# Sparse first feed-forward: routing placed later, shared expert in attention's last slots, constant products in the tile loop, second layer's weights in pieces

## What was changed

- Routing of the first feed-forward: the last four batches are chunks of one batch, and some steps of each chunk stand a slot later or earlier; scatters are dealt to the steps accordingly.
- Shared expert: steps 0 to 5 run in the slots 0 to 4 of attention's last step, steps 6 to 9 after it with the table's products; ScalarE prepares the rows of the next step ahead. Its weights load early.
- Fills: 20 of the 32 are issued by SyncE, 12 by GpSimd after its last scatter.
- Tile loop: ahead of each pair's gate and up products TensorE makes six products of a constant matrix (128 x 128) with a constant of 256 columns, both bfloat16, into a part of the PSUM bank that nobody reads; the experts' numbers are read there too.
- Second attention: the second layer's weights load expert by expert in its steps 1 to 8, where two large loads stood ahead of it; the spreading of the context's values is ScalarE's, not GpSimd's.

```diff
-CHUNKS0 = [(b, b + 1) for b in range(0, B - 2, 2)] + [(B - 2,), (B - 1,)]
+CHUNKS0 = [(b, b + 1) for b in range(0, B - 4, 2)] + [(b,) for b in range(B - 4, B)]
 
...
     f = B + 2
-    put(len(CHUNKS0) - 2, [(f, 6), (f, 7), (f, 7), (f + 1, 0), (f + 1, 0), (f + 1, 1), (f + 1, 1), (f + 1, 2), (f + 1, 2)],
-        (f + 1, 1, "b"))
-    put(len(CHUNKS0) - 1, [(f + 1, 5)] * 7 + [(f + 1, 6)] * 2, (f + 1, 5, "b"))
+    put(len(CHUNKS0) - 2, [(f, 5), (f, 6), (f, 6), (f, 7), (f, 7), (f + 1, 1), (f + 1, 2), (f + 1, 2), (f + 1, 2)], (f + 1, 1, "b"))
+    put(len(CHUNKS0) - 1, [(f + 1, 5)] * 9, (f + 1, 5, "b"))
     return parts, ranks
...
+    if s >= B:
+        return {B: [B - 7, B - 6], B + 1: [B - 5, B - 4], B + 2: [B - 3], B + 3: [B - 2, B - 1]}[s]
     return [s - 7] if alive(s - 7) else []
...
+SHARED_AT = {(B + 3, 0): (0,), (B + 3, 1): (1,), (B + 3, 2): (2,), (B + 3, 3): (3,), (B + 3, 4): (4, 5)}
+SP_FILLS = 20
+BUSY0 = 6
...
                         sp.dma_start(w_gu2[:, :, k, :], w[:, 0:U0 - 1, :].rearrange("p u (r n) -> p (u r) n", r=2)).then_inc(gu0_in, 16)
-                        sp.dma_start(w_sh[k], w[:, U0 - 1, :]).then_inc(gu0_in, 16)
+                        sp.dma_start(w_sh[k], w[:, U0 - 1, :]).then_inc(O.shared_in, 16)
+                    sp.dma_start(wd_sh, t["w_down0"][:, U0 - 1, :]).then_inc(O.shared_in, 16)
...
             sp.wait_ge(G.ends_ready, 1)
-            for e in range(E0):
+            for e in range(SP_FILLS):
                 end = sp.value_load(ends0[0:1, e:e + 1], min_val=0, max_val=E0 * REGION0 - P)
                 sp.dma_start(xs0_dram[bass.ds(end, P), :], zeros[:, 0:ROW0]).then_inc(G.filled, 16)
             sp.wait_ge(G.te_ready, 1)
-            for landed in G.scattered:
-                sp.wait_ge(landed, 8 * K0 * NT)
-            sp.wait_ge(G.filled, 16 * (E0 + 2))
+            sp.wait_ge(G.scattered[0], 8 * K0 * NT + 16 * (E0 - SP_FILLS))
+            sp.wait_ge(G.scattered[1], 8 * K0 * NT)
+            sp.wait_ge(G.filled, 16 * (SP_FILLS + 2))
             for i in range(ST0):
                 row = sp.value_load(row_of0[0:1, i:i + 1], min_val=0, max_val=E0 * REGION0)
...
             sp.wait_ge(G.y_full, ST0 // 2)
-            sp.dma_start(w_gu_s, t["w_gu1"]).then_inc(w1_in, 16)
-            sp.dma_start(w_dn_s, t["w_dn1"]).then_inc(w1_in, 16)
             for s in range(CTX_FIRST, CTX_LAST + 1):
                 if alive(s + 4):
                     sp.wait_ge(G.summed, s + 3)
                     load_rows(s + 4)
+                if 0 <= s - 1 < E1:
+                    sp.dma_start(w_gu_s[:, s - 1, :, :], t["w_gu1"][:, s - 1, :, :]).then_inc(w1_in, 16)
+                    sp.dma_start(w_dn_s[:, s - 1, :, :], t["w_dn1"][:, s - 1, :, :]).then_inc(w1_in, 16)
                 if alive(s - 2):
...
 
+            pool.wait_ge(G.ends_ready, 1)
+            for e in range(SP_FILLS, E0):
+                end = pool.value_load(ends0[0:1, e:e + 1], min_val=0, max_val=E0 * REGION0 - P)
+                pool.dma_start(xs0_dram[bass.ds(end, P), :], zeros[:, 0:ROW0]).then_inc(G.scattered[0], 16)
+
...
+            def shared_step(j):
+
+                def rows(c):
+
+                    at_least(act, G.sh_turned, c)
+                    for k in range(CT):
+                        i = CT * c + k
+                        last = act.activation(sh_xn[:, P * k:P * k + P], X[:, i, :], ACT.Identity, bias=shift_all[:, i:i + 1],
+                                              scale=rstd_all[:, i:i + 1])
+                    last.then_inc(G.sh_xn, 1)
+
+                if j == 0:
+                    rows(0)
+                if j + 1 < NCH:
+                    if j + 1 == NCH - 1:
+                        act.wait_ge(G.shift_ready, B)
+                    rows(j + 1)
+                if 0 < j <= NCH:
+                    act.wait_ge(G.sh_up, j)
+                    at_least(act, G.sh_h, j - 1)
+                    act.activation(sh_s, nat_ps[0][:, :], ACT.Silu).then_inc(G.sh_s, 1)
+                if j < NCH:
+                    act.wait_ge(G.sh_turned, j + 1)
+                    at_least(act, G.sh_up, j)
+                    act.activation(sh_xt, tr_ps[j % 2][:, :], ACT.Copy).then_inc(G.sh_xt, 1)
+
             for s, k in own_slots():
+                if k == 3 and alive(s - 4):
+                    small_rows(s - 4)
                 e, b = own_shared(s, k, "a")
                 if e and e[0] not in "YO" and e != "FK" or e == "YT":
...
-            for j in range(NCH + 2):
+            for j in range(6, NCH + 2):
                 shared_step(j)
...
+                if k == 1 and alive(s - 2):
+
+                    b = s - 2
+                    src = VC[1][:, b, :].rearrange("p (j s d) -> p j s d", s=2, d=D)
+                    at_least(act, A.pv_done, CTX_UNITS * (b - 1))
+                    act.activation(VX[b % 2][0:64, :, 0:D], src[0:64, :, 0, :], ACT.Copy).then_inc(A.vx_ready, 1)
+                    act.activation(VX[b % 2][64:P, :, D + 1:2 * D + 1], src[64:P, :, 1, :], ACT.Copy).then_inc(A.vx_ready, 1)
                 if k == 0 and alive(s - 5):
...
             def shared_step(j):
 
+                if j == 0:
+                    pe.wait_ge(O.shared_in, 48)
+                    for i in range(2):
+                        pe.wait_ge(O.nat_free[i], NJ * B)
+                        pe.wait_ge(O.probs[i], NJ * B)
                 if j < NCH:
...
+                for j in SHARED_AT.get((s, k), ()):
+                    shared_step(j)
+
             pe.wait_ge(O.misc_free, len(OWN_ORDER))
-            pe.wait_ge(gu0_in, 16 * 7)
-            shared_step(0)
+            pe.wait_ge(gu0_in, 16 * 4)
+            shared_step(6)
             pe.wait_ge(G.table_cut, 1)
             pe.transpose(misc[0:E0, 0:P], tiles_f, identf[:, :]).then_inc(G.table_full, 1)
-            shared_step(1)
+            shared_step(7)
             pe.wait_ge(G.table_cut, 2)
             pe.matmul(misc[0:E0, P:2 * P], tri[0:E0, 0:E0], tiles_b, start=True, stop=True).then_inc(G.table_full, 1)
-            shared_step(2)
+            shared_step(8)
             pe.wait_ge(G.table_cut, 3)
             pe.matmul(misc[:, 0:ST0], ones[0:E0, :], marks_b, start=True, stop=True)
             pe.matmul(misc[:, ST0:2 * ST0], ones[0:E0, :], steps_b, start=True, stop=True).then_inc(G.table_full, 1)
-            for j in range(3, NCH + 2):
-                shared_step(j)
+            shared_step(9)
 
...
             es_of = {0: small_experts(0)}
             for p in range(PAIRS0 + 2):
                 if p < PAIRS0:
+                    at_least(pe, G.h_ready, p - 1)
+                    for _ in range(BUSY0):
+                        pe.matmul(nat_ps[p % 2][:, T:2 * T], identb[:, :], mask_nat[:, :, :], start=True, stop=True)
+                    if p + 1 < PAIRS0:
+                        es_of[p + 1] = small_experts(p + 1)
                     pe.wait_ge(G.x_copied, p + 1)
-                    at_least(pe, G.h_ready, p - 1)
                     for k, done in enumerate((G.gate_full, G.up_full)):
                         pe.matmul(nat_ps[p % 2][:, P * k:P * k + P], tile_xt0[:, p % 2, P * k:P * k + P],
                                   w_gu2[:, bass.ds(es_of[p][k], 1), :, :].rearrange("p a v n -> p (a v n)"), start=True, stop=True)                          .then_inc(done, 1)
                 if 0 < p <= PAIRS0:
                     small_turn_h(p - 1)
                 if p + 1 < PAIRS0:
-                    es_of[p + 1] = small_experts(p + 1)
                     small_turn(p + 1)
                 if p > 1:
```

More of the change, by code:

```diff
@@ L103, in place0_parts @@
         f = bs[-1] + 4
-        put(c, [(f, 5), (f, 6), (f, 7), (f + 1, 0), (f + 1, 1), (f + 1, 2), (f + 1, 3), (f + 1, 4), (f + 1, 5)], (f + 1, 2, "b"))
+        put(c, [(f, 5), (f, 6), (f, 7), (f + 1, 0), (f + 1, 1), (f + 1, 2), (f + 1, 3), (f + 1, 3), (f + 1, 4)], (f + 1, 3, "a"))
     f = B + 2
-    put(len(CHUNKS0) - 2, [(f, 6), (f, 7), (f, 7), (f + 1, 0), (f + 1, 0), (f + 1, 1), (f + 1, 1), (f + 1, 2), (f + 1, 2)],
-        (f + 1, 1, "b"))
-    put(len(CHUNKS0) - 1, [(f + 1, 5)] * 7 + [(f + 1, 6)] * 2, (f + 1, 5, "b"))
+    put(len(CHUNKS0) - 2, [(f, 5), (f, 6), (f, 6), (f, 7), (f, 7), (f + 1, 1), (f + 1, 2), (f + 1, 2), (f + 1, 2)], (f + 1, 1, "b"))
+    put(len(CHUNKS0) - 1, [(f + 1, 5)] * 9, (f + 1, 5, "b"))
     return parts, ranks
@@ L115, in scatter0_batches @@
 def scatter0_batches(s):
-    if s >= B + 1:
-        return {B + 1: [B - 6, B - 5], B + 2: [B - 4, B - 3], B + 3: [B - 2, B - 1]}[s]
+    if s >= B:
+        return {B: [B - 7, B - 6], B + 1: [B - 5, B - 4], B + 2: [B - 3], B + 3: [B - 2, B - 1]}[s]
     return [s - 7] if alive(s - 7) else []
@@ L197, in __init__ @@
         self.y_sum = sem("o_y_sum")
-        self.y_ready = sem("o_y_ready")
+        self.shared_in = sem("o_shared_in")
 CTX_UNITS = NJ // 2
@@ L708, in _ @@
                 sp.dma_start(dn[:, :, r, :], t["w_down0"][64 * r:64 * r + 64, 0:U0 - 1, :]).then_inc(gu0_in, 16)
```

(71 more changed lines are left out.)

## The computation

```python
x = x + L0_xattn(layernorm(x), ctx_512, ...)        # 16 heads of 8: causal self + cross
x = x + L0_ffn(layernorm(x), ...)
x = x + L1_xattn(layernorm(x), ctx_512, ...)        # 16 heads of 8: cross
x = x + L1_ffn(layernorm(x), ...)

def L0_ffn(h):                                      # E = 32, I = 64, top 4, from 2 of 4 groups
    scores = sigmoid(h @ router_weight.T)
    topk_idx, topk_w = grouped_top4(scores + router_bias, scores)   # weights normed, times 2.5
    expert_out = (silu(h @ gate_w.T) * (h @ up_w.T)) @ down_w.T     # for every expert
    mixed = (expert_out[topk_idx] * topk_w).sum()
    shared = (silu(h @ shared_gate_w.T) * (h @ shared_up_w.T)) @ shared_down_w.T
    return mixed + shared

def L1_ffn(x):                                      # E = 8, I = 512, top 2
    w, idx = top_k(softmax(x @ gate_w.T), 2); w = w / sum(w)
    return sum_e combine[e] * (silu(x @ gate_e.T) * (x @ up_e.T) @ down_e.T)
```

## Baseline

| | |
|---|---|
| Time before, median of 3 runs | 1484.65 us (1481.84 to 1485.92) |
| Profiled execution: its time, its span | 1478.47 us, 1476.7 us |
| Mean granted clock of TensorE | 0.789 |
| TensorE products, busy | 1131.9 us (77%), 7139 instructions |
| TensorE weight loads, busy | 746.7 us (51%) |
| VectorE, busy | 800.7 us (54%) |
| ScalarE, busy | 539.5 us (37%) |
| GpSimd, busy | 642.5 us (44%) |

### Profiler output for the unedited kernel

The page is one execution under the profiler, slowest core; times in us unless marked ns, Lnnn a source line. Parts: engine busy times, 40 slices in busy tenths (PEclk is TensorE's granted clock), DMA queues, the critical chain, the costliest instruction groups (busy, mean ns, idle before and its releaser), DMA issues. The chain is left out here.

```text
span 1476.7 us, 25868 instructions
## 1 busy us (share of the span) xinstructions
PE 1131.9 (77%) x7139; PEld 746.7 (51%) x7139; DVE 800.7 (54%) x2778; ACT 539.5 (37%) x1282; POOL 642.5 (44%) x827
## 2 busy tenths in 40 slices
PE   6279978889779862699969995267678719999993
PEld 4146655556556531467747774134344406666662
DVE  2266768677676643334324333257776545555554
ACT  3025644545445441433324332033333303333331
POOL 2324326545464257045536555344665552222221
PEclk9989989989989885955555555568876659999997
DMA  7977435544454032333363334433222011111114
GB/s 175 216 201 161 99 67 127 127 101 109 97 134 105 27 89 96 95 89 100 109 149 107 105 101 145 176 84 83 81 64 58 33 61 40 42 41 42 41 42 183
DMA packets 136007, 147.71 MB, mean 100 GB/s; under 512 B 23328, under 2 KB 123168, under 8 KB 133760
## 3 DMA queue, kind: packets, MB, share of 16 engines
q1 hardware_dynamic: 120320, 113.15, 30.1%
q0 software_dynamic: 15552, 32.93, 6.7%
HBM read 74.30 MB, written 64.24 MB: 94 GB/s over the span
## 5 line engine op out<-in xcount | busy, mean ns | idle before, releaser
L884 POOL DMA_INDIRECT y_dram<-region x159 | 152.6, 960 | 166.7 <-ACT region L1080 141.4
L1026 ACT ACTIVATE region<-bank 128x512 f32<-128x512 f32 x256 | 140.1, 596 | 90.2 <-PE bank L1798 89.8
L932 POOL DMA_INDIRECT y_dram<-region,meta_i x71 | 67.6, 952 | 179.5 <-ACT region L1166 176.4
L876 POOL DMA_INDIRECT xs_dram<-region,slot_no x128 | 124.6, 973 | 48.1 <-issue 38.5
L1350 DVE TENSOR_REDUCE nmax<-bank 128x2 f32<-128x512 f32 x128 | 87.7, 685 | 92.7 <-PE bank L1771 90.6
L1970 PE MATMUL bank<-region 64*128 x320 | 97.6, 458 | 0.6 <-ACT region L1080 0.6
L1981 PE MATMUL bank<-region 128*128 x320 | 96.6, 457 | 1.7 <-ACT region L1066 1.7
L1701 DVE COPY region<-bank 128x512 f32<-128x512 f32 x71 | 49.0, 691 | 80.7 <-PE bank L2134 80.7
L1970 PEld LDWEIGHTS bank<-region 64*128 64x128 f32 x320 | 74.1, 320 | 27.1 <-issue 27.1
L2124 PEld LDWEIGHTS bank<-region 128*128 128x128 f32 x568 | 68.8, 191 | 34.1 <-issue 34.1
L1981 PEld LDWEIGHTS bank<-region 128*128 128x128 f32 x320 | 73.3, 318 | 19.6 <-issue 19.6
(11 more groups left out here) (334 smaller groups left out, 2769.0 us busy)
## 6 DMA issues: line engine op xcount, KB each, us to landing
region<-xs_dram SPq DMA_DIRECT2D x160, 102.0 KB, 2.0
region<-own_q_scr SPq DMA_DIRECT2D x16, 768.0 KB
region<-kc_scr SPq DMA_DIRECT2D x2, 3072.0 KB, 16.8
own_q_scr<-q_parts SPq DMA_DIRECT2D x32, 192.0 KB, 2.8
region<-own_k_scr SPq DMA_DIRECT2D x32, 192.0 KB
region<-q_parts SPq DMA_DIRECT2D x96, 64.0 KB, 2.3
region<-xs_dram SPq DMA_DIRECT2D x71, 68.0 KB, 1.8
own_q_scr<-q_parts SPq DMA_DIRECT2D x32, 128.0 KB, 2.8
```

The source lines that it names most:

```text
L876: pool.indirect_dma_start(out=xs0_dram, out_offset=where, in_=xr[:, i % RING, :], in_offset=None)\
L884: pool.indirect_dma_start(out=y0_dram, out_offset=where, in_=tile_y0[:, i % NBUF0, :], in_offset=None)\
L932: pool.indirect_dma_start(out=y_dram, out_offset=where, in_=tile_y[:, q, :], in_offset=None)\
L1026: act.activation(PR_OWN[u % 4][:, i, :], tr_ps[i][:, :], ACT.Exp, scale=SCALE).then_inc(O.probs[i], 1)
```

## Expected

The prediction took TensorE at half clock in the first feed-forward's tile loop as the bound. From 1484.65 us it subtracted 52 (loop), 17 (shared expert), 7 (weights) and 4 (value spreading), giving about 1405 us, range 1384 to 1448 us.

## Timing with the edit

The kernel now needs 7.2% less time.

The changed kernel takes 1376.28 us (median of 4 runs, 1371.4 to 1382.8) against 1483.24 us before: ratio 0.9282, 95% interval 0.9237 to 0.9328, 107 us less. The profiled execution took 1374.68 us, its span is 1373.0 us, and the mean granted clock rose from 0.789 to 0.886.

The account below looks back on a forecast made before the run.

Parts of the forecast that it names:

- The tile loop's clock: First feed-forward's tile loop: constant products bring the full clock, a pair takes 2.65 instead of 3.3 us, about 52 us less.
- the floor of 2.5 us for GpSimd's two stores: Tile loop: two stores of 0.96 us each, about 0.3 us before each, keep a pair from going below 2.5 us.
- the 2.4 us a pair that were reckoned: Tile loop: TensorE's work per pair at full clock, about 1.8 us of its own, 2.4 us with the constant products.
- The shared expert: Between last scatter and first store: moved into attention's last slots, it lets tiles start earlier, 17 us less after costs.
- Weights in pieces: Second attention: smaller weight loads relieve the 12.7 us in which its first scores wait for loads, 7 us less.
- Value spreading on ScalarE: Second attention: spreading the context's values on ScalarE instead of GpSimd, 4 us less.

## Looking back

### Why the prediction was wrong on the size, and where the time came from

The forecast was 1405 us, in a range of 1384 to 1448 us; measured were 1376.28 us, faster than the range holds, 107 us less than before where 80 us were forecast.

**The main cause was left out.** The prediction had no term for the new places of the routing's steps in the first attention, and they are the largest part of the 107 us. With only that part made on the kernel before, the time fell from 1480.17 to 1422.21 us, 58 us, and the tile loop took as long as before (272.9 and 272.0 us). In attention TensorE has the routing's products in one program with attention's and shares one PSUM bank with them; the routing goes by chunks, mostly of two batches. In each chunk TensorE stood still for up to 3.8 us until VectorE had the selection that the rank product (the product that numbers each expert's rows) needs, for up to 2.9 us until VectorE had read that product out of the bank, and for up to 1.1 us until ScalarE had scaled the rows. Rows scaled earlier, alone, gave 9 us; the rank product read earlier, alone, 20 us; read earlier and also made a slot later, 34 us; all of it, with smaller last chunks, 58 us. (The profiled spans are shorter by 11, 11, 23 and 53 us. The second and third medians stand against runs of the kernel before that spread by 18 us, so their size is uncertain.) Two things were paid back: the waits themselves, and the clock, whose mean from 200 to 445 us is 0.90 before, 0.90 to 0.91 with each of the three smaller edits, and 0.98 when only 1.2 us a chunk for the selection remain. By an estimate from TensorE's records in that stretch, two thirds of the gain there are idle time and one third is shorter busy time. The profile had a hint that was passed over: from 200 to 400 us TensorE was busy 82 to 86 of each 100 us at 0.90 to 0.93 of the clock, and the prediction looked only at what follows attention. The Trainium skill's page "TensorE: Matmul & The Clock Gate", in "A second HAM failure mode: psum-queue depth-cycling", tells that short idles between groups of products throw the clock back and forth, and that the throughput lost is that of falling and rising again. Here the trace agrees: with the waits, of the stretches of 20 us every third is at 1.00 and the others at 0.82 to 0.91; without them none is below 0.91 and most are at 1.00.

**The tile loop's clock: the mechanism right, the size off.** The step was that dense constant products lift the loop from half clock and that a pair falls from 3.3 to 2.65 us, worth 52 us. The clock did rise, 0.50 to 1.00; without the products in the changed kernel it is 0.50 again and the kernel takes 1401.07 us. But the loop gave back 34 us (272.0 to 237.9 us), of which the products carry 24 us, and a pair takes 2.8 us, 0.3 us above the floor of 2.5 us for GpSimd's two stores, where 0.15 us had been allowed. TensorE is nearer to its own limit than the 2.4 us a pair that were reckoned: it is busy 72.98 of 80 us, 2.56 us a pair. In the trace GpSimd waits for ScalarE's weighting, and VectorE, which supplies the weights, waits 77 us in the loop for earlier stores to land. Which of these sets the 2.8 us was not tested.

**The shared expert: wrong in sign.** The prediction counted 17 us for moving most of it ahead, since GpSimd lay idle 46.4 us while it ran. From the final counts to the first tile it is indeed 17 us less (47.4 and 30.2 us), but 13 us of that come without the move. With the shared expert put back behind attention and all else changed, the kernel takes 1360.5 us, against 1376.28 us: the move costs 16 us by the medians. In the profiled executions the first store comes 17.7 us earlier without the move, the last store 12.7 us and the end 8 us. The move puts 18.8 us between the last residual sum and the final counts (12.0 and 30.8 us), and on those wait the last scatter and the fills of the experts' ends. The idle stretch had two parallel causes, and the wrong one was named: SyncE's 32 fills, 1.15 us apart, took from 582.2 to 617.5 us before and held the first tile load until 620.3 us, so the shared expert, which ended at about 628 us, was worth some 4 us. (A load comes 3.5 us ahead of its transpose in the changed kernel.) The 14 us by which the stretch is shorter with the shared expert behind it (48.2 us with the routing part alone, 34.3 us with the rest too) come with 12 fills given to GpSimd, together with a faster shared expert: ScalarE prepares the next rows ahead, and a step takes 3.2 us instead of 5.1 us. These two were not separated.

**Weights in pieces: right sign, wrong wait.** The prediction took 7 us out of a 12.7 us wait of the first scores for their loads. That wait remained, 12.3 us. The stage became 12.6 us shorter. In the trace the loads of the stored rows no longer stand behind the large weight loads: before, SyncE issued the weights at 914.7 us and the next rows from 918.5 us, and GpSimd could add them up only at 935.8 us; after, the same rows were issued from 826.1 us and added up at 829.5 us. The longest wait for rows went from 16.1 to 5.0 us. All five kernels with the two large loads take 43.4 to 43.9 us for this stage, the three with pieces 30.9 to 31.1 us. The pieces were not run without the value spreading on ScalarE, so the cause rests on the order in the traces.

**Value spreading on ScalarE: no gain to be seen.** It was given 4 us. TensorE's wait for it, 34.2 us in 25 stops before, is gone, yet the second attention with its routing takes 269.9 us against 269.3 us. The kernels that keep the old spreading range from 265.4 to 274.6 us in this stage, so a gain of 4 us could not be told from one trace, and it was not run alone.

By size, roughly, since the numbers come from different pairs of kernels: routing 58 us, products 24 us, fills and a faster shared expert 14 us, handover to the second attention 13 us, the loop's other edit (the experts' numbers read earlier, never run alone) 7 to 11 us, and minus 16 us for the moved shared expert make 100 to 104 of the 107 us.

### What to carry to other kernels

When a side task shares an engine's program order and a PSUM bank with the main pipeline, list that engine's waits for each step of it: several short ones add up, and the last of them can be worth more than its length, because the clock may come back only when it is gone. Before work is moved off the end of a stage, look for everything else that ends at the same time (here a chain of 1.2 us fills), since the second latest bounds the gain; and ask what the moved work is now ahead of. A part that loses can hide in a change that wins: put each part back alone.

### What the runs showed of the hardware that was not expected

A loop with TensorE's records busy 79.99 of 80 us stayed at 0.50 of the clock, the 1.2 GHz level, while the same loop with six constant bf16 products a pair, busy 72.98 of 80 us, is granted 1.00. So a busy share near 1 in the records did not bring the full clock here. After the stop at the large load the clock of the kernel with the products went from 0.50 at 690 to 700 us to 0.92 in the next 10 us; before, it stayed at 0.50 to the loop's end. What the gate counts was not measured. The Trainium skill's page "TensorE: Matmul & The Clock Gate", in "What's actually happening", describes the throttled state as the default that activity releases. By that rule alone the loop without the products, busy throughout by its records, would have run at 2.4 GHz; the trace differs, and the measurement decides.

The fills, direct stores of 102 KB each that SyncE issues with a row number from a register, were 1.15 to 1.2 us apart, so 32 of them took 35 us; the twelve that GpSimd issues took 6.5 us, 0.54 us each.
